# A fused attention and expert layer: 64-wide values in column-half pairs, a separate output projection, and scores computed three octets ahead

### What does this kernel compute?

```python
x = x + tanh(g_xattn) * attention(layernorm(x), ctx, ctx, Wq, Wk, Wv, Wo, bo)
x = x + tanh(g_ffn) * experts(layernorm(x), router_w, w_gate, w_up, w_down)

# attention, b, q, k the batch, query and key; h one of 16 heads of width 64
qh = (query @ Wq.T).reshape(b, q, 16, 64) / 8
kh = (key @ Wk.T).reshape(b, k, 16, 64)
vh = (value @ Wv.T).reshape(b, k, 16, 64)
attn = softmax(einsum('bqhd,bkhd->bhqk', qh, kh))
out = einsum('bhqk,bkhd->bqhd', attn, vh).reshape(b, q, 1024) @ Wo.T + bo

# experts: per token the two best of 8 logits, gates g = sigmoid(logit), divided by their sum
out = sum over the two experts e of g_e * ((silu(xt @ w_gate[e]) * (xt @ w_up[e])) @ w_down[e])
```

### What was edited?

Wv and Wo are no longer folded. The value projection is 64 wide per head, 1024 columns per batch in place of 2048 (V has 4 parts per unit in place of 8). Probabilities times values now give the transposed output of two heads in one 128-row tile, one head in the columns 0 to 63 of the array and one in 64 to 127; ScalarE copies that tile to SBUF once per octet (`oT`), and a new fill WO multiplies it with Wo once per batch. The scores have four PSUM banks in place of two and are computed three octets ahead, the exponentials two ahead and the normalization one ahead; the two halves of the transposed probabilities share one PSUM bank, and the outputs have one. Fills are dealt to the slots B, C and D anew; those of slot C go to VectorE and all others to ScalarE, where before A and B were VectorE's. The four scatters of a unit are issued as two and two, two octets later, and the experts' weights are split within the first body of the loop rather than ahead of it. The scheme of slots is a table, and so most of the diff; its core:

```diff
-STEPS = BB * OB
+US = UB * OB
+STEPS = BU * US
 NBODY = B // BB
 NOCT = B * OB
 NUNIT = B // UB
...
+AHEAD_SCORES = 3
+AHEAD_EXP = 2
+PRING = 4
...
 def fills_at(j, first, last):
-    q, bb, even = j % (UB * OB), j // OB, j % OB == 0
...
-    slots = {"A": [], "B": [], "C": []}
-    if not even and not (first and bb < 1):
-        slots["A"].append(("X2T", 0, bb - 1))
-    if not even and not (first and bb < 1):
-        slots["B"].append(("LG", 0, bb - 1))
-    due = {
-        0: {"A": [("V", 1)], "B": [("V", 2), ("V", 3)], "C": [("V", 4), ("V", 5)]},
-        1: {"A": [("V", 6)], "B": [("V", 7)]},
-        2: {}, 3: {},
+    us, q = divmod(j, US)
+    slots = {"B": [], "C": [], "D": []}
+    ahead = {
+        0: {"B": [("QK", 2)], "C": [("QK", 3)], "D": [("QK", 4), ("V", 0)]},
+        1: {"B": [("QK", 5)], "C": [("QK", 6)], "D": []},
+        2: {"B": [("QK", 7)], "C": [("XT", 0), ("V", 1)], "D": [("V", 2), ("V", 3)]},
+        3: {"B": [("QK", 0)], "C": [("QK", 1)], "D": []},
     }[q]
-    ahead = {
-        0: {},
-        1: {"B": [("XT", 0)], "C": [("QK", 0)]},
-        2: {"A": [("QK", 1)], "B": [("QK", 2), ("QK", 3)], "C": [("QK", 4)]},
-        3: {"A": [("QK", 5)], "B": [("QK", 6), ("QK", 7)], "C": [("V", 0)]},
-    }[q]
-    for s, parts in due.items():
-        slots[s] += [(name, part, None) for name, part in parts]
-    if q == 3 and not (first and j < 4):
-        slots["C"].append(("RK", 0, j // 4 - 1))
-    if last and j == UB * OB:
+    for s, parts in ahead.items():
+        for name, part in parts:
+            unit = us + 2 if q == 3 or name == "XT" else us + 1
+            if not (last and unit >= BU):
+                slots[s].append((name, part, unit))
+    if q == 3 and not (first and us == 0):
+        slots["B"].append(("RK", 0, us - 1))
+    if j % OB == 1 and not (first and j < OB):
+        slots["C"].append(("X2T", 0, j // OB - 1))
+        slots["D"].append(("LG", 0, j // OB - 1))
+    if first and j == 0:
+        slots["D"].append(("V", 2, 0))
+    if first and j == 1:
+        slots["C"].append(("V", 3, 0))
+    if last and j == US:
         slots["B"].append(("CT", 0, 0))
-    if not (last and j >= UB * OB):
-        for s, parts in ahead.items():
-            slots[s] += [(name, part, None) for name, part in parts]
+    if j % OB == 1:
+        slots["D"].append(("WO", 0, j // OB))
     return slots
...
-def on_vector(when, part):
-    return part % 2 == 1 if when is None else when in "AB"
-def prologue_fill(name, part):
-    return Fill(PROLOGUE.index((name, part)))
+def on_vector(s, part):
+    return part % 2 == 1 if s is None else s == "C"
...
-        w_hi = [sb(f"w{c}_hi", [P, NCH * P], F32R) for c in "qk"]
-        w_lo = [sb(f"w{c}_lo", [P, NCH * P], F32R) for c in "qk"]
-        wvo_hi = sb("wvo_hi", [P, H * P], F32R)
-        wvo_lo = sb("wvo_lo", [P, H * P], F32R)
+        w_hi = [sb(f"w{c}_hi", [P, NCH * P], F32R) for c in "qkv"]
+        w_lo = [sb(f"w{c}_lo", [P, NCH * P], F32R) for c in "qkv"]
...
-        v = sb("v", [P, UB, H, P])
-        woT = v[:, 1, 0:8, :]
...
-        p_buf = sb("p_buf", [P, 2, 2, 512])
-        pT_buf = sb("pT_buf", [P, 2, 2, 512])
...
+        v = sb("v", [P, BU, UB, OB, 512])
+        woT = sb("woT", [P, NCH, P])
+        oT = sb("oT", [P, OB, 512])
...
+        p_buf = sb("p_buf", [P, 2, PRING, 512])
+        pT_buf = sb("pT_buf", [P, 2, 512])
...
-        s_ps = [ps("sa"), ps("sb")]
-        t_ps = [ps("ta"), ps("tb")]
-        o_ps = [ps("oa"), ps("ob")]
+        s_ps = [[ps(f"s{c}{par}") for c in "ab"] for par in range(2)]
+        t_ps, o_ps = ps("t"), ps("o")
         pj = [ps("pj0"), ps("pj1")]
...
-            def scatter_unit(u, us, earlier, n=0):
+            def address_unit(u, us, earlier):
...
-                for b in range(UB):
-                    for k in range(K):
-                        nc.gpsimd.indirect_dma_start(
-                            sorted_rows[n], bass.IndirectOffsetOnAxis(slot[:, us, b, k:k + 1], axis=0),
-                            rows[:, us * UB + b, k, :], None).then_inc(scattered[us], 16)
+            def scatter_batch(us, b, n=0):
+                for k in range(K):
+                    nc.gpsimd.indirect_dma_start(
+                        sorted_rows[n], bass.IndirectOffsetOnAxis(slot[:, us, b, k:k + 1], axis=0),
+                        rows[:, us * UB + b, k, :], None).then_inc(scattered[us], 16)
...
             def body(bd):
                 for j in range(STEPS):
+                    us, q = divmod(j, US)
+                    if bd.first and j + 2 < E:
+                        split_expert(j + 2)
                     if j % OB == 0 and not (bd.first and j == 0):
                         root_x2(bd.batch(j // OB - 1))
-                    if j % 4 == 2 and not (bd.first and j < 4):
-                        count_unit(bd.unit(j // 4 - 1), (j // 4 + 1) % BU)
-                    if j % 4 == 2 and not bd.last:
-                        residual(bd.unit(j // 4 + 2), j // 4, 16 * bd.it + 32)
-                    if j % 4 == 0 and not bd.last:
-                        root_x(bd.unit(j // 4 + 2))
-                    if j % 4 == 3:
-                        us = j // 4
-                        ru = bd.unit(us - 1)
-                        if bd.last and us == BU - 1:
-                            root_x2(B - 1)
-                        if not (bd.first and us == 0):
-                            scatter_unit(ru, (us + 1) % BU, None if bd.first or (bd.second and us == 0) else
-                                         16 * UB * K * (bd.it + (us - 1)), 1 if bd.last and us == BU - 1 else 0)
+                    if q == 0 and not bd.last:
+                        root_x(bd.unit(us + 2))
+                    if q == 0 and not bd.first:
+                        address_unit(bd.unit(us - 2), us, None if bd.second else 16 * UB * K * (bd.it - 1))
+                        scatter_batch(us, 0)
+                    if q == 1 and not bd.first:
+                        scatter_batch(us, 1)
+                    if q == 2 and not (bd.first and us == 0):
+                        count_unit(bd.unit(us - 1), (us + 1) % BU)
+                    if q == 3 and not bd.last:
+                        residual(bd.unit(us + 2), us, 16 * bd.it + 32)
+            for e in range(2):
+                split_expert(e)
             body(FIRST)
...
-                    op = nc.scalar.activation(p_buf[:, c, par, i * P:(i + 1) * P], s_ps[c][:, i * P:(i + 1) * P], ACT.Exp,
-                                              bias=neg_max[c][:, i:i + 1], scale=1.0, accum_out=sums[c][:, i:i + 1])
-                op.then_inc(exp_ready[c], 1)
-            def move_transposed(n, c, par, early=False):
+            def exps(n, c, m, heads, early=False):
+                if heads[0] == 0:
+                    if not early:
+                        act.wait_ge(transposed[c], n - (PRING - 1))
+                    act.wait_ge(max_ready[c], n + 1)
+                for i in heads:
+                    op = nc.scalar.activation(p_buf[:, c, m % PRING, i * P:(i + 1) * P], s_ps[m % 2][c][:, i * P:(i + 1) * P],
+                                              ACT.Exp, bias=neg_max[c][:, m % 2, i:i + 1], scale=1.0,
+                                              accum_out=sums[c][:, m % 2, i:i + 1])
+                if heads[-1] == 3:
+                    op.then_inc(exp_ready[c], 1)
+            def move_turned(n, c, early=False):
                 act.wait_ge(transposed[c], n + 1)
                 if not early:
-                    act.wait_ge(pv_done[c], n - 1)
-                nc.scalar.copy(pT_buf[:, c, par, :], t_ps[c][:, :]).then_inc(probsT_ready[c], 1)
+                    act.wait_ge(pv_done, n)
+                nc.scalar.copy(pT_buf[:, c, :], t_ps[:, :]).then_inc(probsT_ready[c], 1)
+            def move_values(n, o):
+                act.wait_ge(pv_done, n + 1)
+                nc.scalar.copy(oT[:, o, :], o_ps[:, :]).then_inc(oT_ready, 1)
             def gate_exps(u, us):
...
             def body(bd):
                 for j in range(STEPS):
                     n = bd.octet(j)
-                    more = not (bd.last and j == STEPS - 1)
+                    more = not (bd.last and j + AHEAD_EXP >= STEPS)
+                    early = bd.first and j + AHEAD_EXP < PRING
                     def run(s):
-                        for name, part, _, f in bd.slot(j, s):
-                            move(name, part, f, bd.unit_of(name, part, j), s)
-                    run("A")
+                        for name, part, ref, f in bd.slot(j, s):
+                            move(name, part, f, ref, s)
+                    move_turned(n, 0, early=bd.first and j == 0)
                     if more:
-                        exp_quad(n + 1, 0, (j + 1) % 2, early=bd.first and j == 0)
-                    for c in range(2):
-                        move_transposed(n, c, j % 2, early=bd.first and j < 2)
+                        exps(n + AHEAD_EXP, 0, j + AHEAD_EXP, (0, 1), early)
```

(253 more changed lines are left out.)

224 lines of the change are left out of this document (93 added, 131 removed).

### What does the profiler show before the change?

One profiled execution on the slowest core, in us unless ns is written; L12 is line 12 of the kernel. 1 busy time (PEld: TensorE's weight loads), 2 busy tenths in 40 slices (PEclk: granted clock), 3 DMA queues, 4 the chain that ended last, 5 costly groups with the idle time before them and its releaser, 6 DMA issues.

```text
span 708.5 us, 17379 instructions
## 1 busy us (share of the span) xinstructions
PE 625.4 (88%) x4803; PEld 545.3 (77%) x4804; DVE 509.8 (72%) x1479; ACT 399.0 (56%) x1553; POOL 277.4 (39%) x565
## 2 busy tenths in 40 slices
PE   3899989998989898988989898989897898998981
PEld 3688969797878787887979696878786787777871
DVE  4787868686868686776867786868587565765556
ACT  2476746565556665555656565555565456555550
POOL 4751242424242434333332424242323464556753
PEclk9999999999999999999999999999999899999997
DMA  8300000000000000000000000100001232244387
GB/s 238 108 17 1 17 16 17 17 16 30 0 30 0 30 10 20 15 15 15 15 15 15 15 15 24 36 15 0 16 5 43 66 86 66 83 112 106 87 240 207
DMA packets 48472, 33.25 MB, mean 47 GB/s; under 512 B 5416, under 2 KB 45488, under 8 KB 48432
## 3 DMA queue, kind: packets, MB, share of 16 engines
q1 hardware_dynamic: 39152, 21.10, 11.2%
q0 software_dynamic: 4608, 9.51, 4.0%
q10 hardware_dynamic: 4672, 2.17, 1.1%
HBM read 19.03 MB, written 13.73 MB: 46 GB/s over the span
## 4 chain that ended last, share of the span: by engine, by line
PE 46%; DVE 21%; issue 14%; POOL 11%; DMA 3%; ACT 3%; DVEq 1%; POOLq 1%; SPq 1%; ACTq 0%
PE ob L950 7%; POOL sorted_rows L601 7%; PE pj L854 6%; PE pj L856 4%; PE pj L855 4%; PE pj L1051 4%; PE sa L927 3%; DVE p_buf L1266 2%; PE tb L938 2%; PE ta L938 2%; DVE qkT L1181 2%; DVE neg_maxb L1258 2%; DVE x_all L1207 2%; DVE xcT_lo L1184 1%; PE ta L1026 1%
## 5 line engine op out<-in xcount | busy, mean ns | idle before, releaser
L707 ACT ACTIVATE p_buf<-sa,neg_maxa 128x128 f32<-128x128 f32 x256 | 90.7, 366 | 78.1 <-DVE neg_maxa L1258 75.8
L601 POOL DMA_INDIRECT sorted_rows<-rows,slot x64 | 66.6, 1041 | 166.5 <-DVE rows L1151 128.9
L650 POOL DMA_INDIRECT results<-y,places x80 | 78.0, 975 | 51.6 <-issue 27.9
L707 ACT ACTIVATE p_buf<-sb,neg_maxb 128x128 f32<-128x128 f32 x256 | 93.0, 405 | 0.0
L927 PEld LDWEIGHTS sa<-qkT 64*128 64x128 f32 x512 | 62.5, 189 | 17.0 <-issue 11.2
L927 PE MATMUL sa<-qkT 64*128 64x128 f32 x512 | 74.8, 287 | 0.8 <-DVE qkT L1181 0.8
L927 PE MATMUL sb<-qkT 64*128 64x128 f32 x512 | 74.8, 287 | 0.0
L1181 DVE COPY v<-pj 128x512 f32<-128x512 f32 x80 | 54.6, 687 | 23.3 <-PE pj L856 22.6
L854 PE MATMUL pj<-wvo_hi,xcT_lo 128*128 128x512 f32 x128 | 63.5, 496 | 6.9 <-DVE v L1181 4.5
L518 POOL TENSOR_SCALAR ve<-mv 128x1 f32<-128x1 f32 (+1 forms) x48 | 12.6, 262 | 145.4 <-DVE mv L1212 106.9
L950 PE MATMUL ob<-v,pT_buf 128*128 128x128 f32 x512 | 65.0, 281 | 3.1 <-ACT pT_buf L715 3.0
(11 more groups left out here) (204 smaller groups left out, 1803.4 us busy)
## 6 DMA issues: line engine op xcount, KB each, us to landing
xt<-sorted_rows SPq DMA_DIRECT2D x80, 65.0 KB, 1.9
qkT<-results SPq DMA_DIRECT2D x16, 256.0 KB, 4.4
x_in<-in_x SPq DMA_DIRECT2D x16, 128.0 KB, 2.2
c_in<-in_ctx SPq DMA_DIRECT2D x16, 128.0 KB, 2.3
out<-qkT ACTq DMA_DIRECT2D x8, 256.0 KB, 2.6
results<-y,places POOLq DMA_INDIRECT x80, 2.3
sorted_rows<-pad_rows SPq DMA_DIRECT2D x2, 520.0 KB
sorted_rows<-pad_rows SPq DMA_DIRECT2D x16, 65.0 KB
```

The source lines that it names most:

```text
L601: nc.gpsimd.indirect_dma_start(sorted_rows[n], bass.IndirectOffsetOnAxis(slot[:, us, b, k:k + 1], axis=0), rows[:, us * UB + b, k, :], Non ...
L650: nc.gpsimd.indirect_dma_start(results, bass.IndirectOffsetOnAxis(places[:, r:r + 1], axis=0), y[:, r, :], None)\
L707: op = nc.scalar.activation(p_buf[:, c, par, i * P:(i + 1) * P], s_ps[c][:, i * P:(i + 1) * P], ACT.Exp, bias=neg_max[c][:, i:i + 1], scal ...
```

### How fast was the old version?

| | |
|---|---|
| time, median of three runs | 711.55 us (709.96 to 711.62) |
| span of the profiled execution | 708.5 us |
| TensorE busy | 625.4 us, 88% of the span |
| VectorE busy | 509.8 us, 72% |
| ScalarE busy | 399.0 us, 56% |
| GpSimd busy | 277.4 us, 39% |
| shares of the chain that ended last | TensorE 46%, VectorE 21%, issue 14%, GpSimd 11% |
| VectorE copy of a 128x512 value fill | 80 times, mean 687 ns |
| ScalarE copy of a 128x512 value fill | 48 times, mean 586 ns |
| first load of an expert tile (xt) issued | at 552.6 us |

### What did the forecast say?

TensorE was taken to bound the attention stage, 31.4 us for each of 16 units; about 28 us was expected, 3.4 less, so 16 x 3.4 = 54 us off, giving 660 us, range 638 to 692 us.

### Faster or slower?

The kernel now needs 13.4% more time.

The changed kernel takes 806.42 us (805.35 to 808.13, four runs) against 711.59 us: a ratio of 1.134, with a 95% interval of 1.131 to 1.137. It is 94.8 us slower, where 660 us was forecast.

A forecast was written before the change was run, and what follows sets the result against it.

The forecast's parts named there:

- TensorE's sum: Attention stage: TensorE's work per unit falls from 29.4 us only to about 27 us.
- The waits: Attention stage: shorter TensorE waits give the greater part of the 3.4 us gained per unit.
- waits for the normalized rows: Attention stage: the router's transpose stood 2 us per unit for these rows, behind a burst of scatters.
- the greater part of the gain would be waits: Attention stage: of 3.4 us gained per unit, most comes from waits, as TensorE's sum falls only to about 27 us.
- The end of the stage: Attention stage before the change: runs from near 35 us to near 538 us, about 503 us of the span.
- ScalarE as the near rival: Attention stage: ScalarE rises from 19.4 to some 23.5 us per unit, beside VectorE falling from 24.7 to about 20.
- Lockstep of TensorE and ScalarE: Attention stage, strongest way to a slower kernel: 32.5 us per unit, about 730 us; chance of slower 0.09.
- The expert stage and the prologue: Outside attention: expert stage stays, being the same code; prologue loses weight folding but projects more ahead, counted as nothing.

### Why was the prediction wrong?

The forecast was 660 us, and the kernel took 806.4. The main cause is the order in which ScalarE empties the two PSUM banks of the fills, the projections, transposes and router products that TensorE does between the steps of attention. In the changed kernel their evictions stand in ScalarE's queue behind exponentials that are computed two octets ahead, and behind copies for which ScalarE itself waits on TensorE; and TensorE waits for the banks. With nothing changed but ScalarE's order (slot B's evictions before the second transposed half, slot C's before the output copy) the same kernel took 658.0 us: the order cost 148.4 us, and without that cost the change is worth about 54 us, as 711.6 stands to 658.0.

**TensorE's sum.** It was put at about 27 us per unit, down from 29.4: V at half width, value products in column halves that pair, and a separate output projection. That held for the work. At a granted clock of 1.00 an octet's value products took 1.09 us where they had taken 1.95. Over the whole attention stage, from 35 us to the first transpose of an expert tile and divided by 16 units, TensorE was busy 29.9 us per unit before and 27.3 us with ScalarE's order altered. In the changed kernel the same work took longer, 29.5 us per unit, or 617.2 us in the whole kernel against 585.8, as stretches of it ran at a granted clock of 0.50.

**The waits.** This is the step that failed. The forecast had units of 28 us over 27 us of TensorE work, so 1 us of idle TensorE per unit in place of 2: it counted on shorter waits for the normalized rows, and on scores three octets ahead, with which maxima, exponentials and sums were no longer to hold the transposes. Over the same stage TensorE stood idle 2.6 us per unit before, 9.0 us in the changed kernel, and 1.8 us with ScalarE's order altered. The old waits did go: the 2 us per unit for the normalized rows are in no list of the changed kernel, though which part of the change removed them was not tried. But only the waits through scores, maxima and exponentials had been thought through. The fills have a loop of their own: a fill needs a bank, the bank needs the eviction of the fill two before it, and the eviction needs its turn in ScalarE's queue. That the table of slots gave slot B to ScalarE instead of VectorE was counted as 0.59 us of work per eviction, and not as a place in a queue. In one octet a projection was complete at 304.9 us and ScalarE began to evict it at 307.0 us, after it had waited for the second half of the transposed probabilities, copied it and done two more exponentials. The Trainium skill, "PSUM — Partial Sum Buffer", section "Engine vs sequencer instructions", says that the queues of ScalarE and VectorE are strictly first in, first out; the trace agrees, with that delay of 2.1 us. The waits of this loop, with those for the router's copy, came to 124.9 us in the changed kernel and to 6.1 us in the reordered one. In the even part of the stage the unit, measured from one cast of the transposed input to the next on ScalarE, went from 33.3 us (four units from 208.3 to 341.5 us) to 39.5 us (three from 220.6 to 339.1), and with the order changed to 28.8 us (five from 199.5 to 343.4).

That the greater part of the gain would be waits, as the forecast said, was wrong too. The forecast's own terms give 2.4 us of 3.4 per unit to TensorE's sum, and where the gain was reached, with ScalarE's order altered, 39.6 of the 51.5 us by which the span fell were busy time of TensorE. The end of the stage, put near 538 us, was early as well: the first expert tile was issued at 552.6 us.

**ScalarE as the near rival.** Its load was put at 23.5 us per unit; the reordered kernel shows 48.1 us of 60 in the even part, 23.1 us per unit, with TensorE busy 57.3 us of the same 60. Lockstep of TensorE and ScalarE was named as the danger and priced at 32.5 us per unit, about 730 us, but laid to the added copies, to the shared bank of transposed probabilities and to column halves that don't pair. In the changed kernel the waits for that bank and its copies were 5.7 us, and the halves paired. With the evictions of slot B (four of a unit's eight projections of queries and keys) given to VectorE and ScalarE's order left as it was, the kernel took 808.8 us, as they stand behind maxima and normalizations there. The Trainium skill, "TensorEngine Tiling (Array Packing)", section "Performance Considerations", warns that tiling speeds up TensorE and not the evacuation of PSUM, and advises to use ScalarE and VectorE both. Here TensorE did come to wait for copies out of PSUM, but for those of the fills, which are not tiled, and through their place in the queue: no wait for the copy of the tiled outputs is in the changed kernel's list of TensorE's waits, and sharing out the copies of fills anew left the time where it was (808.8 against 806.4 us).

**The expert stage and the prologue.** The expert stage was to stay as it is, and did: from the first transpose of a row tile to the end, 153.5 us before and 153.9 us after. The prologue was counted as nothing; the first value products start at 42.4 us in place of 37.1, a small part of the loss.

### What carries over to other kernels?

When work is pipelined further ahead, look up for every PSUM bank which instruction frees it and what stands in front of that instruction in its engine's queue; a copy that TensorE waits for belongs ahead of work that is needed an octet later. Busy shares don't show this: in the changed kernel TensorE was at 77% and ScalarE at 57%. The list of TensorE's waits with their releasers, and the step before the releaser in the chain, do. Moving such a copy to an emptier engine helps only if its turn comes earlier there.

### What was not expected of the hardware?

A wait of TensorE can cost more than its length. After gaps of 2.2 and 1.9 us in the changed kernel the granted clock stood at 0.63 and then 0.50 for 4.4 and 3.2 us, and 16 value records took 1.98 us in place of 1.09. Over the whole kernel TensorE's busy time for the same work was 31.4 us longer than with ScalarE's order altered. An estimate from the mean granted clocks and spans (0.938 of 803.4 us, 0.967 of 657.0 us) lays some 28 us of that to the clock. How much it is depends on which gaps remain. With only slot B's evictions moved ahead on ScalarE, waits of 67.2 us for the router's copy and the cast input were left, and the granted clock from 40 to 560 us was 0.99. With only slot C's moved ahead, waits of 61.9 us for the evictions of projections were left, and it was 0.95. Why the latter gaps lower it more was not tried.
